# Value products after all the exponentials, in query-major form, and the rounding, gelu and last-stage orders that go with them

## The chip, the cores and the metric

The kernel runs on the 8 cores of one Trainium2 chip. Each core computes two of the 16 sequences on its own; the cores exchange nothing. The metric is device time in microseconds of the slowest core, lower is better.

## What is computed

A transformer layer on x of 16 x 2048 x 1024: attention with 16 heads of width 64 in 4 key/value groups, then a feed-forward block whose weights are rounded to three values and whose activations are rounded to 8 bits. The reference, cut to what matters:

```python
xn = layernorm(layernorm(x))                 # eps 1e-5, then 1e-6
q = layernorm(xn @ Wq, per head)             # 16 heads x 64
k, v = split(xn @ Wkv)                       # 4 groups x 64 each
k = layernorm(k, per head)
attn = softmax(q @ k.T / 8)                  # 2048 x 2048 for each head
x = x + (attn @ v) @ Wout
# feed-forward, w1 4096 x 1024, w2 1024 x 4096
def quant_act(x):  s = 127 / clip(max|x|, 1e-5); return clip(round(x*s), -128, 127) / s
def quant_weight(w): s = clip(mean|w|, 1e-5);    return clip(round(w/s), -1, 1) * s
h = gelu(quant_act(layernorm(x)) @ quant_weight(w1).T)
x = x + quant_act(h) @ quant_weight(w2).T
```

## The kernel before

Everything is written for each engine by hand, with semaphores between them: sP counts for PE, sV for DVE, sA for ACT, sS2 and sE for the score matmuls and exponentials of the attention core, and the d... ones for DMA. `VS` and `AS` make DVE or ACT wait for its own instruction. `barrier()` makes SP, PE, DVE and ACT wait for all the counts reached so far. SP starts every DMA; GpSimd does nothing after its first four memsets. Each piece given to an engine is a body of its own, and in the trace ScalarE loads an activation table at the start of nearly every body that uses it.

The stages of a core are, in order: casting of the attention weights and the rounding of w1 (`w_mean`, `w_tern`); for each of the two sequences layer norm (`ln12_phase`), projections, normalization of the heads (`headln_phase`), the largest key norm (`mk2_phase`), the attention core (`attn_core_phase`) and the output projection (`wout_phase`); then layer norm and rounding of activations (`ln3_quant_phase`), first feed-forward product, gelu and rounding (`ffn1_phase`), rounding of w2, and the last product (`ffn2_phase`).

**Attention core.** For each chunk c of two heads ACT squares the queries (L742). For each head hp DVE scales the queries by 1/8 into qt65 (L752), and PE and DVE take turns four times (L760, L768) to make row 64 of qt65, a bias by which the exponential needs no running maximum. Then come two blocks of 1024 queries each (qb); a sequence has 32 blocks, and i numbers them. In a block, for 16 key tiles kt, PE multiplies keys and queries into one of two score buffers (L812, two matmuls of 512 columns), ACT takes the exponential into one of four slots of pslab (L786), and two tiles later PE multiplies the values with it (`pv_pair`, L798): the values, 65 wide with a column of ones, are stationary and 512 columns of pslab move, so that the result ps_FM is 65x1024, its last row the softmax sum. At the end DVE takes the reciprocal of that one row (L830, two halves), copies the 64 others out (L834), SP sends the reciprocal to DRAM and back to 64 partitions, and DVE multiplies (L862) one block later. The first `pv_pair` of the next block waits for the copies.

**Rounding.** In `ln3_quant_phase` and `ffn1_phase` DVE scales, adds 128, casts to an integer and back, and repairs the cast with passes that compare the remainder with 0.5 and -0.5. In `ffn1_phase` a block of 512 tokens first runs 32 products; DVE evicts them (L1162) into four tiles of 128x4096. For each tile ACT then applies gelu (L1173), and DVE takes the maximum (L1180), scales (L1190) and rounds in four slices of 1024 (L1194 to L1199). The last pass writes bf16 with the offset of 129 still in it; PE transposes the tile in four rounds (L1209), DVE copying each out (L1217).

**Last stage.** `ffn2_phase` takes the offset out again: PE sums the columns of w2 (L1258), and ACT adds -129 times that sum as a bias (L1298) when it evicts a product (L1288). The block's outputs go to four DMAs; the next block's 4 MB load (hqin, L1279) is started by SP right behind them.

**Normalization.** One over the square root is Ln, then Exp with scale -1/2, on ACT, in the layer norms (L423, L424 and L1029, L1030) and the head norms (L597, L598).

## Time and profile before

| | |
|---|---|
| median of 2 runs | 8446.82 us (8439.07 to 8454.58) |
| profiled execution | 8485.04 us, span of its slowest core (core 7) 8483.5 us |
| spans of the 8 cores | 8410.2 to 8483.5 us |
| mean granted clock of the cores | 0.659 to 0.667 |
| PE matmul busy | 3805.1 us, 45% |
| DVE busy | 3257.0 us, 38% |
| ACT busy | 1958.5 us, 23% |
| the chain that ended last, by engine | PE 35%, DVE 34%, ACT 15%, DMA 8% |

Times are microseconds unless marked ns. L and a number is a line of the kernel before. A busy share is over the whole span, so it mixes stages with different limits. The granted clock is TensorE's, as a share of 2.4 GHz; 0.50 is the 1.2 GHz level.

### The profile page before, as it was taken

The numbers are of one execution on the slowest core, as the hardware profiler recorded it, in microseconds if no ns is written. First come the engines' busy times: TensorE is split into PE (matmuls) and PEld (weight loads), VectorE is DVE, ScalarE is ACT, GpSimd is POOL, SyncE is SP. The second block draws the span as 40 slices with busy tenths as digits, with TensorE's granted clock in tenths as the row PEclk, the third lists the DMA queues.
The fourth block names the chain that finished last, engine by engine and source line by source line (L and its number), as shares of the span: only waits on it lengthen the run. The fifth ranks groups of instructions, "written<-read, shape, count | busy, mean of one in ns | idle before, by whom it ended". The sixth has DMA issues, their size and how long they took to land.

```text
span 8483.5 us, 45646 instructions; the slowest of 8 cores (8410.2 to 8483.5 us)
## 1 busy us (share of the span) xinstructions
PE 3805.1 (45%) x13312; PEld 1439.7 (17%) x13312; DVE 3257.0 (38%) x4015; ACT 1958.5 (23%) x2197; POOL 0.2 (0%) x4
## 2 busy tenths in 40 slices
PE   4315375666664365566665400222233333035555
PEld 0000121122221121122222100111111111012222
DVE  0341413233331223333332167666666666740000
ACT  1102220455543230255553211000000000001111
POOL 0000000000000000000000000000000000000000
PEclk8657565676666585567776555655666666568778
DMA  4233100000001100000000110111111111211221
GB/s 160 93 115 116 43 0 0 5 8 9 8 9 45 60 18 0 2 9 8 9 8 23 48 45 32 57 50 45 49 36 60 60 60 60 69 65 67 79 79 57
DMA packets 125661, 374.77 MB, mean 44 GB/s; under 512 B 9241, under 2 KB 75166, under 8 KB 119282
## 3 DMA queue, kind: packets, MB, share of 16 engines
q1 hardware_dynamic: 125426, 371.86, 13.1%
q8 instruction: 121, 1.98, 0.1%
q14 instruction: 114, 0.93, 0.0%
HBM read 296.07 MB, written 75.76 MB: 44 GB/s over the span
## 4 chain that ended last, share of the span: by engine, by line
PE 35%; DVE 34%; ACT 15%; DMA 8%; issue 6%; DVEq 1%; SPq 0%; ACTq 0%
ACT pslab L786 8%; PE ps_F L1288 6%; PE ps_F L1149 5%; DVE rlrow L830 5%; PE pss L274 4%; PE ps_S L812 2%; PE ps_FM L798 2%; PE ps_W L900 2%; PE ps_qn L760 2%; DVE htile L1196 2%; DVE hflt L1197 2%; DVE hqtm L1199 2%; PE ps_mu L618 2%; DMA w1tb<-scr_w1t 2%; DVE colmisc L1180 2%
## 5 line engine op out<-in xcount | busy, mean ns | idle before, releaser
L786 ACT ACTIVATE pslab<-ps_S 128x1024 bf16<-128x1024 f32 x1024 | 992.1, 1022 | 283.7 <-PE ps_S L812 278.2
L830 DVE RECIPROCAL rlrow<-ps_FM 1x512 f32<-1x512 f32 x128 | 429.0, 3352 | 1178.8 <-PE ps_FM L798 1171.8
L812 PE MATMUL ps_S<-qt,kt 65*128 65x512 bf16 x2048 | 729.5, 449 | 156.9 <-ACT pslab L786 121.5
L798 PE MATMUL ps_FM<-pslab,vaug 128*65 128x512 bf16 x2048 | 703.0, 432 | 169.6 <-DVE aostg L834 149.1
L1209 PE MATMUL ps_trH<-s_idb,hqtm 128*128 128x128 bf16 x1024 | 129.4, 306 | 1101.4 <-DVE colmisc L1202 1000.2
L1288 PE MATMUL ps_F<-hqin,w2tb 128*128 128x512 bf16 x2048 | 487.8, 399 | 264.5 <-DMA hqin<-scr_hq 264.5
L274 PE MATMUL pss<-wab,s_onescolf 128*1 128x512 f32 x512 | 310.4, 756 | 544.5 <-ACT wab L254 407.9
L1149 PE MATMUL ps_F<-w1tb,yi_fm 128*128 128x512 bf16 x2048 | 460.4, 388 | 139.1 <-DMA w1tb<-scr_w1t 138.9
L760 PE MATMUL ps_qn<-qsq,s_bo 128*65 128x512 f32 x256 | 232.1, 1007 | 374.6 <-DVE qt L768 325.1
L1173 ACT ACT_TABLE_LOAD x32 | 41.1, 1283 | 1546.8 <-DVE htile L1162 1546.3
L1298 ACT ACT_TABLE_LOAD x64 | 82.1, 1283 | 1186.6 <-PE ps_F L1288 1186.6
L1162 DVE TENSOR_SCALAR htile<-ps_F,c1c 128x512 f32<-128x512 f32 x256 | 192.3, 751 | 407.5 <-PE ps_F L1149 407.5
L1318 DVE COPY oasm<-ps_F2T 128x512 f32<-128x512 f32 x64 | 44.3, 692 | 748.7 <-PE ps_F2T L1308 748.7
L798 PEld LDWEIGHTS ps_FM<-pslab,vaug 128*65 128x65 bf16 x2048 | 243.8, 125 | 501.5 <-issue 360.3
L1288 PEld LDWEIGHTS ps_F<-hqin,w2tb 128*128 128x128 bf16 x2048 | 209.6, 103 | 520.4 <-issue 312.3
L1209 PEld LDWEIGHTS ps_trH<-s_idb,hqtm 128*128 128x128 bf16 x1024 | 99.0, 137 | 1133.7 <-issue 1133.7
L900 PE MATMUL ps_W<-ao_b,wout_b 128*128 128x512 bf16 x512 | 210.3, 585 | 176.5 <-DMA scr_x<-x2asm 144.6
L812 PEld LDWEIGHTS ps_S<-qt,kt 65*128 65x128 bf16 x2048 | 184.7, 108 | 601.6 <-issue 568.6
L1103 PE MATMUL ps_tr<-s_idb,f_yib 128*128 128x128 bf16 x256 | 32.4, 306 | 545.8 <-DVE f_yib L1087 545.8
L1149 PEld LDWEIGHTS ps_F<-w1tb,yi_fm 128*128 128x128 bf16 x2048 | 203.0, 100 | 394.8 <-issue 167.6
L786 ACT ACT_TABLE_LOAD x64 | 82.1, 1283 | 682.6 <-PE ps_S L812 682.6
L254 ACT ACTIVATE wab<-wst 128x1024 f32<-128x1024 f32 (+1 forms) x80 | 125.4, 1568 | 348.9 <-PE pss L274 346.6
(186 smaller groups left out, 4588.3 us busy)
## 6 DMA issues: line engine op xcount, KB each, us to landing
w1tb<-scr_w1t SPq DMA_DIRECT2D x64, 1024.0 KB, 6.2
wst<-w1t SPq DMA_DIRECT2D x24, 2048.0 KB, 8.4
wst<-w2t SPq DMA_DIRECT2D x96, 512.0 KB, 3.8
xstage<-x SPq DMA_DIRECT2D x64, 512.0 KB, 4.0
scr_hq<-hqfm SPq DMA_DIRECT2D x8, 4096.0 KB, 14.5
hqin<-scr_hq SPq DMA_DIRECT2D x8, 4096.0 KB
rlb<-scr_rl SPq DMA_DIRECT2D x64, 256.0 KB, 3.5
scr_x<-x2asm SPq DMA_DIRECT2D x32, 512.0 KB, 2.8
```

The lines of the kernel that those rows point to most:

```text
L274: ins = q.matmul(out=pss[:], lhsT=onescolf[:], rhs=wab[:, 512 * s:512 * (s + 1)], start=(r == 0 and s == 0), stop=(r == rows - 1 and s == ...
L618: q.matmul(out=psmu[:, 512 * s:512 * (s + 1)], lhsT=sel[:, 128 * c:128 * (c + 1)], rhs=sums[:, 1024 * H + 512 * s:1024 * H + 512 * (s + 1) ...
L760: sP.inc(q.matmul(out=psn[:], lhsT=bo65[:, 65 * hp:65 * (hp + 1)], rhs=qsq[:, 512 * quarter:512 * (quarter + 1)], start=True, stop=True))
L786: sE.inc(q.activation(out=pslab[:, 1024 * (gl % 4):1024 * (gl % 4 + 1)], in_=psS[kt % 2][:], func=AF.Exp))
L798: ins = q.matmul(out=psFM[:, 512 * s:512 * (s + 1)], lhsT=vaug[:, 1040 * g + 65 * j: 1040 * g + 65 * (j + 1)], rhs=pslab[:, 1024 * (gl % 4 ...
L812: ins = q.matmul(out=psS[kt % 2][:, 512 * s:512 * (s + 1)], lhsT=kt65[:, N * g + 128 * kt: N * g + 128 * (kt + 1)], rhs=qt65[hb][:, 1024 * ...
L830: VS(q, q.reciprocal(out=rlrow[0:1, 1024 * ph + 512 * s:1024 * ph + 512 * (s + 1)], in_=psFM[64:65, 512 * s:512 * (s + 1)]))
L900: ins = q.matmul(out=psW[:, half:half + 512], lhsT=wout_b[:, D * ic + 128 * dc: D * ic + 128 * (dc + 1)], rhs=ao_b[:, N * ic + 512 * tb: N ...
L1149: ins = q.matmul(out=psF[:, half:half + 512], lhsT=yi_fm[:, NSEQ * N * ic + 128 * tg: NSEQ * N * ic + 128 * (tg + 1)], rhs=w1tb[:, HID * b ...
L1162: sV.inc(q.tensor_scalar(out=htile[:, HID * tt + 512 * hb: HID * tt + 512 * (hb + 1)], in0=psF[:, half:half + 512], scalar1=c1c[:, tg:tg + 1],
L1209: ins = q.transpose(out=pstr[:, 128 * j:128 * (j + 1)], in_=hqtm[:, 128 * hc:128 * (hc + 1)], identity=idb[:])
L1288: ins = q.matmul(out=psF[:, half:half + 512], lhsT=w2tb[:, 1024 * hc + 128 * dc: 1024 * hc + 128 * (dc + 1)], rhs=hqin[:, 512 * hc:512 * ( ...
```

## The change

In the attention core each block now does its 16 score tiles and exponentials first, into 16 slots of pslab. Then, for each of eight tiles of 128 queries, PE adds up 16 matmuls in which the exponentials are stationary (128x128) and the 65 value columns move; the result is 128x65 in one PSUM buffer. DVE takes the reciprocal of its last column and multiplies the other 64 by it into ao_tm. The next chain waits for that. When a chunk of two heads is done, PE transposes its 16 tiles of ao_tm in two rounds and DVE copies them into ao_b. The row of reciprocals, its way through DRAM and the product with the broadcast are gone, and so are the semaphores sS2, sE, dRa and dRb. DVE's query scaling waits for all of PE's work given so far, and so does Square.

In all three normalizations Ln and Exp become Sqrt on ACT and a reciprocal on DVE; in the head norms that is one more DVE operation on 16x2048 or 4x2048, in the layer norms it takes the place of a copy. Both roundings have one more comparison pass, with 1.5. In `ffn1_phase` a subtraction of 129 per slice is added, and each gelu waits for all of DVE's work given so far (sV.n) instead of the last eviction of its own tile. In `ffn2_phase` the column sums and the bias are gone, the eviction is a plain copy, and each block ends with a barrier, in place of waits that let the next block's load start earlier. The diff, cut to its core:

```diff
-                AS(q, q.activation(out=colmisc[:, 4:5], in_=colmisc[:, 3:4], func=AF.Ln))
-                AS(q, q.activation(out=colmisc[:, 4:5], in_=colmisc[:, 4:5], func=AF.Exp,
-                                   scale=nhalfcol[:, 0:1]))
+                AS(q, q.activation(out=colmisc[:, 4:5], in_=colmisc[:, 3:4], func=AF.Sqrt))
...
-                VS(q, q.tensor_copy(out=colmisc[:, 5:6], in_=colmisc[:, 4:5]))
+                VS(q, q.reciprocal(out=colmisc[:, 5:6], in_=colmisc[:, 4:5]))
...
-            AS(q, q.activation(out=sumsq[:], in_=sumsq[:], func=AF.Ln))
-            sA.inc(q.activation(out=sumsq[:], in_=sumsq[:], func=AF.Exp,
-                                scale=nhalfcol[0:nhd, 0:1]))
+            sA.inc(q.activation(out=sumsq[:], in_=sumsq[:], func=AF.Sqrt))
 
         @blk.vector
         def _(q):
             q.wait_ge(sA.h, ba + 1)
+            VS(q, q.reciprocal(out=sumsq[:], in_=sumsq[:]))
             sV.inc(q.tensor_copy(out=qsq[0:nhd, 0:N], in_=sumsq[:]))
...
-        psFM = st.enter_context(nc.psum_tensor(_u("ps_FM"), [65, 1024], F32))
+        psPV = st.enter_context(nc.psum_tensor(_u("ps_PV"), [128, 65], F32))
...
-                def _(q, c=c, hp=hp, hb=hb):
-                    if c > 0:
-                        q.wait_ge(sS2.h, s2v(4 * (c - 1) + 2 * hp + 1, 15))
+                def _(q, c=c, hp=hp, hb=hb, tgt=sP.n):
+                    q.wait_ge(sP.h, tgt)
...
                 for qb in range(2):
-                    i = 4 * c + 2 * hp + qb
-                    ph = i % 2
-                    coords[i] = (c, hp, qb)
-
...
+                    bpS, baE = sP.n, sA.n
 
                     @blk.tensor
-                    def _(q, g=g, hb=hb, qb=qb, i=i, bvq=bvq, evp=drain_rec[i - 1]):
...
+                    def _(q, g=g, hb=hb, qb=qb, bvq=bvq, baE=baE):
                         q.wait_ge(sV.h, bvq)
                         for kt in range(16):
-                            gprev = 16 * i + kt - 2
-                            if gprev >= 0:
-                                q.wait_ge(sE.h, e0 + gprev + 1)
+                            q.wait_ge(sA.h, baE + max(0, kt - 1))
                             for s in range(2):
                                 ins = q.matmul(
                                     out=psS[kt % 2][:, 512 * s:512 * (s + 1)],
                                     lhsT=kt65[:, N * g + 128 * kt: N * g + 128 * (kt + 1)],
                                     rhs=qt65[hb][:, 1024 * qb + 512 * s: 1024 * qb + 512 * (s + 1)],
                                     start=True, stop=True)
-                            sS2.inc(ins)
-                            if kt >= 2:
-                                pv_pair(kt - 2)
...
+                            sP.inc(ins)
+
+                    @blk.scalar
+                    def _(q, bpS=bpS):
+                        for kt in range(16):
+                            q.wait_ge(sP.h, bpS + kt + 1)
+                            sA.inc(q.activation(out=pslab[:, 1024 * kt:1024 * (kt + 1)],
+                                                in_=psS[kt % 2][:], func=AF.Exp))
+                    baE2 = sA.n
+
+                    for qt in range(8):
+                        @blk.tensor
+                        def _(q, g=g, qt=qt, baE2=baE2, tgtV=sV.n):
+                            q.wait_ge(sA.h, baE2)
+                            q.wait_ge(sV.h, tgtV)
+                            for kc in range(16):
+                                ins = q.matmul(
+                                    out=psPV[:],
+                                    lhsT=pslab[:, 1024 * kc + 128 * qt: 1024 * kc + 128 * (qt + 1)],
+                                    rhs=vaug[:, 1040 * g + 65 * kc: 1040 * g + 65 * (kc + 1)],
+                                    start=(kc == 0), stop=(kc == 15))
+                            sP.inc(ins)
+
                         @blk.vector
...
+                        def _(q, hp=hp, qb=qb, qt=qt, tgt=sP.n):
+                            q.wait_ge(sP.h, tgt)
+                            VS(q, q.reciprocal(out=colmisc[:, 8:9], in_=psPV[:, 64:65]))
+                            qtg = 8 * qb + qt
+                            sV.inc(q.tensor_scalar(
+                                out=ao_tm[:, 128 * qtg + 64 * hp: 128 * qtg + 64 * (hp + 1)],
+                                in0=psPV[:, 0:64], scalar1=colmisc[:, 8:9],
+                                scalar2=None, op0=OP.mult))
+
+            for half in range(2):
+                @blk.tensor
+                def _(q, half=half, tgt=sV.n):
+                    q.wait_ge(sV.h, tgt)
+                    for j in range(8):
+                        qtg = 8 * half + j
+                        ins = q.transpose(out=psTR[:, 128 * j:128 * (j + 1)],
+                                          in_=ao_tm[:, 128 * qtg:128 * (qtg + 1)],
+                                          identity=idb[:])
+                    sP.inc(ins)
+
+                @blk.vector
+                def _(q, c=c, half=half, tgt=sP.n):
+                    q.wait_ge(sP.h, tgt)
+                    sV.inc(q.tensor_copy(
+                        out=ao_b[:, N * c + 1024 * half: N * c + 1024 * (half + 1)],
+                        in_=psTR[:]))
+
+                @blk.tensor
+                def _(q, tgt=sV.n):
+                    q.wait_ge(sV.h, tgt)
...
-        pslab = core_sc.enter_context(nc.sbuf_tensor(_u("pslab"), [128, 4 * 1024], BF16))
-        attn_core_phase(b, pslab)
+        pslab = core_sc.enter_context(nc.sbuf_tensor(_u("pslab"), [128, 16 * 1024], BF16))
+        ao_tm = core_sc.enter_context(nc.sbuf_tensor(_u("ao_tm"), [128, 16 * 128], BF16))
+        attn_core_phase(b, pslab, ao_tm)
...
+                VS(q, q.scalar_tensor_tensor(out=yjunk[:, 0:D], in0=ytmp[:], scalar=1.5,
+                                             in1=yjunk[:, 0:D], op0=OP.is_gt, op1=OP.add))
...
-                def _(q, tt=tt, tgt=bv + 4 * 7 + tt + 1):
+                def _(q, tt=tt, tgt=sV.n):
...
-                        VS(q, q.scalar_tensor_tensor(out=hqtm[:, 1024 * sl:1024 * (sl + 1)],
-                                                     in0=hs, scalar=-0.5,
+                        VS(q, q.scalar_tensor_tensor(out=hflt[:], in0=hs, scalar=1.5,
+                                                     in1=hflt[:], op0=OP.is_gt, op1=OP.add))
+                        VS(q, q.scalar_tensor_tensor(out=hflt[:], in0=hs, scalar=-0.5,
                                                      in1=hflt[:], op0=OP.is_ge, op1=OP.add))
+                        VS(q, q.tensor_scalar(out=hqtm[:, 1024 * sl:1024 * (sl + 1)], in0=hflt[:],
+                                              scalar1=129.0, scalar2=None, op0=OP.subtract))
                     sV.inc(q.tensor_copy(out=colmisc[:, 15:16], in_=colmisc[:, 7:8]))
...
-                    sA.inc(q.activation(out=wsc[:, half:half + 512],
-                                        in_=psF[:, half:half + 512],
-                                        func=AF.Identity, bias=w2cs[:, dc:dc + 1]))
+                    sA.inc(q.copy(out=wsc[:, half:half + 512], in_=psF[:, half:half + 512]))
...
-            y_done = dO.n
-            st_done = sV.n
-        barrier()
+            barrier()
         st.close()
```

## Rows read from the trace of the kernel before

**Rows 1.** Stages: us, busy us (count) of PE, PEld, DVE, ACT, POOL, clock, DMA, GB/s.

```profile
1541.80:2605.20 1063.40, 700.63 (x2176) 235.15 (x2176) 352.73 (x240) 564.71 (x560) 0.00 (x0) 0.71 0.03 8
5460.00:7290.00 1830.00, 589.84 (x3072) 301.91 (x3072) 1165.18 (x1248) 156.82 (x64) 0.00 (x0) 0.63 0.17 54
```

**Rows 2.** Timeline, an attention block: start, duration, engine, line, operation [idle before <-releaser].

```profile
1557.06 1.86 PE L812 MATMUL ps_S<-qt,kt 65*128 65x512 bf16 x4 [1.00 <-DVE qt L768]
...
1559.44 1.94 ACT L786 ACTIVATE pslab<-ps_S 128x1024 bf16<-128x1024 f32 x2
...
1560.61 1.01 PE L812 MATMUL ps_S<-qt,kt 65*128 65x512 bf16 x2 [1.69 <-ACT pslab L786]
...
1561.72 1.02 ACT L786 ACTIVATE pslab<-ps_S 128x1024 bf16<-128x1024 f32 x1 [0.34 <-PE ps_S L812]
...
1564.91 11.22 ACT L786 ACTIVATE pslab<-ps_S 128x1024 bf16<-128x1024 f32 x12 [0.46 <-PE ps_S L812]
...
1576.98 6.80 DVE L830 RECIPROCAL rlrow<-ps_FM 1x512 f32<-1x512 f32 x2 [20.07 <-PE ps_FM L798]
...
1585.31 1.03 PE L798 MATMUL ps_FM<-pslab,vaug 128*65 128x512 bf16 x2 [4.87 <-DVE aostg L834]
```

**Rows 3.** Timeline: a round of eight transposes, and the column sums of w2.

```profile
5554.37 1.01 PE L1209 MATMUL ps_trH<-s_idb,hqtm 128*128 128x128 bf16 x8 [1.05 <-DVE hqfm L1217]
...
7511.05 4.67 PE L1258 MATMUL ps_CS<-s_onescolb,w2tb 128*128 128x1 bf16 x170 [228.63 <-issue]
```

**Rows 4.** Timeline, the bias chain before an attention block.

```profile
1541.83 1.28 ACT L742 ACT_TABLE_LOAD   x1 [14.47 <-DVE mk L706]
...
1550.28 0.75 DVE L768 TENSOR_SCALAR qt<-ps_qn,mk 1x512 bf16<-1x512 f32 x1 [2.20 <-PE ps_qn L760]
...
1551.17 1.94 PE L760 MATMUL ps_qn<-qsq,s_bo 128*65 128x512 f32 x2 [1.00 <-DVE qt L768]
```

**Rows 5.** Groups by line: count | busy us, mean ns of one | idle before, releasers.

```profile
L830 DVE RECIPROCAL rlrow<-ps_FM 1x512 f32<-1x512 f32 x128 | 429.0, 3352 | 1178.8 <-PE ps_FM L798 1171.8 <-DVE rlrow L830 0.5
...
L1162 DVE TENSOR_SCALAR htile<-ps_F,c1c 128x512 f32<-128x512 f32 x256 | 192.3, 751 | 407.5 <-PE ps_F L1149 407.5
...
L1197 DVE SCALAR_TENSOR_TENSOR hflt<-htile,hflt 128x1024 f32<-128x1024 f32 x128 | 156.9, 1225 | 13.7 <-DVE htile L1196 0.5
...
L1173 ACT ACTIVATE htile<-htile 128x4096 f32<-128x4096 f32 x32 | 115.8, 3618 | 0.4
...
L1087 DVE TENSOR_SCALAR f_yib<-f_yjunk 128x1024 bf16<-128x1024 f32 x32 | 22.2, 694 | 3.4
...
L752 DVE TENSOR_SCALAR qt<-q_ln 64x2048 bf16<-64x2048 bf16 x32 | 22.0, 688 | 2.4 <-issue 1.4
...
L1030 ACT ACTIVATE colmisc<-colmisc,nhalfcol 128x1 f32<-128x1 f32 x32 | 9.4, 294 | 3.0 <-ACT colmisc L1029 0.2
...
L598 ACT ACTIVATE hl_sumsq<-hl_sumsq,nhalfcol 16x2048 f32<-16x2048 f32 (+1 forms) x4 | 8.0, 2001 | 0.4
...
L1258 PEld LDWEIGHTS ps_CS<-s_onescolb,w2tb 128*128 128x128 bf16 x256 | 7.0, 104 | 230.1 <-issue 230.1
...
L1187 DVE RECIPROCAL colmisc<-colmisc 128x1 f32<-128x1 f32 x32 | 5.0, 157 | 0.2 <-issue 0.2
...
L1188 DVE TENSOR_SCALAR colmisc<-colmisc 128x1 f32<-128x1 f32 x32 | 4.9, 154 | 3.8 <-DVE colmisc L1187 0.5
```

**Rows 6.** Timeline, DVE in the first feed-forward stage, a second tile's reduce.

```profile
5787.88 4.41 DVE L1180 TENSOR_REDUCE colmisc<-htile 128x1 f32<-128x4096 f32 x1
```

**Rows 7.** Timeline, SP at a block boundary of the last stage.

```profile
7639.12 0.38 SPq L1279 DMA_DIRECT2D hqin<-scr_hq  x1
```

**Rows 8.** Stages again: bias chain and block start, head norm, output projection.

```profile
1545.28:1563.00 17.72, 12.01 (x18) 2.54 (x19) 2.99 (x4) 4.25 (x4) 0.00 (x0) 0.50 0.00 1
1228.00:1231.00 3.00, 3.00 (x4) 1.02 (x4) 0.00 (x0) 0.00 (x0) 0.00 (x0) 0.50 0.00 0
2681.00:2684.00 3.00, 1.88 (x11) 1.17 (x12) 0.69 (x1) 0.96 (x2) 0.00 (x0) 1.00 0.00 0
```

169 lines of the change are left out of this document (20 added, 149 removed).

## The prediction

> **What bounds the kernel now.** I read the windows by stage first [rows 1]: the two attention cores take 1063.4 us each (the first is shown; the second spans 3531 to 4595 us), so 2127 us of the 8483.5 us span, and the first feed-forward stage 1830 us. In neither is an engine busy throughout: in the attention core PE is busy 700.63 us and ACT 564.71 us of 1063.40, so the order of work matters as much as its amount. Next the timeline of one attention block (16 key tiles for 1024 queries) [rows 2]. After a slow start the exponentials run back to back, 12 in 11.22 us, with score and value matmuls beneath them. Then the block ends badly: two reciprocals of one partition take 6.80 us, and the next block's value matmuls, at 1585.31, sat idle 4.87 us for the copy behind them. A block and its share of preparation cost 2127/64 = 33.2 us. For the small costs I took, in this order, the groups of instructions, the timelines around a bias chain, the quantizer and the last stage's block boundary, and last the granted clock by stage; they are named where they are used.
>
> **The change, step by step: the attention core.** It has 64 blocks. Now all 16 exponentials end before any value matmul, so their times add. The rearranged value product then has eight chains of 16 matmuls, each followed by a DVE reciprocal and multiply which PE waits for.
>
> Score part, at the 1.2 GHz level: from the first score matmul to the first exponential 1559.44 - 1557.06 = 2.38 us, table load included [rows 2]. With two score buffers, exponential k+2 follows exponential k by one score pair and two waits: 1561.72 - 1559.44 = 2.28 us per two. So 7 x 2.28 + 1.94 (the pair's row) = 17.9 us. PE goes on 0.15 us after an exponential's end (1560.61 against 1559.44 + 1.02). Sum 20.4 us.
>
> Value part: eight transposes of 128 columns take 1.01 us, their weight loads hidden [rows 3]; less 0.3 for the last one that is 0.10 to 0.107 apart, so 65 columns are 0.054 apart, and a chain of 16 is 15 x 0.054 + 0.24 (the last one's latency, an estimate from the 0.3 for 128 columns) = 1.05 us. To DVE 0.11: in the bias chain [rows 4] PE idles 1.00 us, of which DVE's row is 0.75 and the way back 1551.17 - 1551.03 = 0.14. The reciprocal of 128x1: 0.16 (157 ns in [rows 5], reading SBUF). The wait between dependent small operations: 0.12 (3.8 us in 32, in [rows 5]). The multiply of 128x64: 751 ns is for 512 columns, 448 fewer at about 1.04 ns leave 0.28. The period is 1.05 + 0.11 + 0.16 + 0.12 + 0.28 + 0.14 = 1.86 us, and seven periods and a chain make 14.1 us. A block is 34.5 us.
>
> Around it, per chunk of two heads: four blocks 138.0. Two bias chains of four quarters at 2.94 (1.94 + 1.00, [rows 4]): 23.6, unchanged in kind. Before the second: last reciprocal and multiply, the query scaling 0.69 [rows 5] and waits, 1.5. At the chunk's end two rounds of eight transposes and a 0.69 copy: from the last chain's end 0.67 + 0.14 + 1.01 + 0.11 + 0.69 + 0.25 + 1.01 = 3.9. Then, since Square waits for these transposes, its table load and itself before the first bias matmul, 3.4 (the load's 1.28 in [rows 4]). Sum 170.4 us, times 16 chunks 2727 us, against 2127: **+600 us**. What goes (6.80 of reciprocals, two copies, the broadcast through DRAM) is in the 2127. The DMA pairs removed were behind other work; SP carries nothing else in that stage.
>
> **First feed-forward stage.** DVE sets its second half alone [rows 6]. Per slice of 1024 one more comparison pass, 1.225 + 0.10 gap, and one 0.694 + 0.10 subtraction [rows 5]: 2.13 us, times 128 slices = 272. The gelu now waits for all that DVE was given before it. Before, the gelu of tile 1 lay under tile 0's quantizing. The reduce of a later tile follows at once, at 5787.88, with no idle time before it [rows 6]. Now DVE stands still for 0.10 + 1.28 + 3.62 + 0.10 plus the lost overlap 0.08 = 5.2 us in each of 32 tiles (the first tile's gelu lay beneath the last drains of the matmuls): 166; the load's 1.28 is that of [rows 4], the gelu's 3.62 in [rows 5]. Together **+438 us**. No cover is there: PE, SP and ACT have nothing to do in it.
>
> **Small edits.** Head normalization, four calls: Exp goes (2.0 [rows 5] and a 0.1 gap), a reciprocal of 16x2048 comes. The only long one is 1x512 at 3352 ns [rows 5], 6.25 ns an element, so 2048 take 12.95 us: +10.9 each, **+44**; below, a rate like a copy's 1.22 us would give -4. Layer norms, 64 tiles: the second ACT operation leaves a chain that DVE waits for (294 ns [rows 5] and its wait, 0.38) = -24; the reciprocal costs what the copy did, 157 for 154. The third quantizing pass in 32 tiles adds 1.33 each, +43. Net **+18**. No table load is added: before, a body pays one load at its start [rows 4] though it mixes functions. Last stage: the column sums go, 256 pairs from 7511.05 on with a DVE step and a barrier, -10 [rows 3]; the eviction is a copy of 586 ns for 687, PE waiting each time, -6 for 64. The barrier of each block makes the next 4 MB load wait for the last output to land: the load was issued at 7639.12 already behind the last of the block's four sums [rows 7], so a landing of about 3 us is exposed, less 0.8 of contention that goes (this load took 13.5 us to PE's start, the first one 12.7); 7 x 2.3 = +16. Net **0**.
>
> Sum 600 + 438 + 44 + 18 + 0 = +1100 us. On the profiled execution's 8485.0 that is 9585; it was 38 above the median, so on the median 8446.8 it is **9547 us**.
>
> **A rule on weight loads.** Of 256 pairs of a 128x128 bf16 load and a one-column matmul the first 170 took 4.67 us, 27.5 ns a pair [rows 3], though each load's own duration is 104 ns [rows 5]. The Trainium skill, "TensorE: Matmul & The Clock Gate", section "LDWEIGHTS (loading the stationary operand)", gives columns divided by 1.2 in ns, 107 for 128, and lets the contraction length not matter. By that rule loads would pace the chains at 107 ns instead of 54, 8192 x 0.053 = 434 us more, an estimate; the trace does not agree with it, and its 27.5 ns leave the sum as it is. The same page's section "Weight-path perf modes — Fast Weight Load (FWL) and DoubleRow" has a faster load for full bf16 weights.
>
> **Rivals.**
> A, the clock rises in the score part. The 66% busy bias chains and the block's first microseconds, dense at their end, stay at 0.50, as does a fully busy stretch on 16 partitions, while a stretch of the output projection has 1.00 at 63% busy [rows 8]. Score matmuls alone, on 65 partitions and about 75% busy, lie between. At the fast level exponentials set the pace, 0.935 each, 15.0 for 17.9 us: 64 x 2.9 = -188, giving 9359. If the value chains ran fast too (paced 0.0275 apart, last 0.2, so 0.61 for 1.05): another 512 x 0.44 = -225, 9134.
> B, weight loads are not hidden under 65-column matmuls: each pair takes 54 + 27.5 ns, so 8192 x 0.0275 = +225, 9772. For it: no bf16 row has a matmul of more than one column and fewer than 128. Against: transposes run at their column time.
> C, loads set the pace at their shown duration, 104 ns: 8192 x 0.05 = +410, 9957. Against: the pairs at 27.5 ns. The skill's rule on loads, above, speaks for it.
> D, Square and Sqrt change tables in every layer-norm tile: one exposed load for each of 64 tiles, +82, 9629. Before shows no such alternation.
> E, not slower: the value chains run under the exponentials, and the dense PE is granted the fast level. That saves 14.1 + 2.9 us a block, 64 x 17.0 = 1088, giving 8459. It decides once 14.6 us of a block vanish, which brings the sum within 2%. Against it stands the code: each chain waits for the sixteenth exponential.
>
> **How the numbers follow.** Forecast as summed 0.52; A in scores only 0.20; A in both 0.06; B 0.10; C 0.03; D 0.03; E 0.01; 0.05 for mixtures outside. The predicted time is the first. From 9340 (A in scores, and some of the reciprocal's lower bound) to 9780 (B) holds the first, A in scores, B and D, 0.85; an even mixture of a partly raised clock lies inside too. 2% is about what a measurement of this kernel can tell from no change; every case but E is over 8% above the time before: slower 0.98, within 2% 0.01, faster 0.01.
>
> **What would show it.** The attention stage at 1364 us a sequence; ACT idle about 14 us a block; score pairs every 1.14 us at a clock near 0.50; value matmuls 0.054 apart, chains 1.86 apart; DVE idle some 5 us on gelu in every tile; reciprocals of 16x2048 at 13 us. A chain period away from 1.86 by 0.2 moves 100 us. What would make the forecast wrong: a clock that rises, loads that show, or a DVE multiply from PSUM that costs more than its row's length says.

## The result, and the profile after

The changed kernel takes 9565.91 us (median of 11 runs, 9550.03 to 9583.36), the kernel before 8457.17 us (10 runs, 8439.07 to 8505.27). The ratio is 1.1293, 95% interval 1.1267 to 1.1319: slower, 19 us above the 9547 us forecast and inside its range. The profiled execution took 9583.84 us (span 9582.3 us, core 7) against the 9585 worked out for it. The 19 us come from the step from that execution to the median: the changed kernel's lay 18 us above its median, where the forecast had taken off the 38 us by which that of the kernel before lay above its own.

The stages, each from its first instruction to that of the next, on core 7 in both traces:

| stage | before | after | difference | forecast |
|---|---|---|---|---|
| attention core, two | 2125.3 | 2739.3 | +614.0 | +600 |
| first feed-forward stage | 1821.9 | 2256.4 | +434.5 | +438 |
| head normalization, two | 695.7 | 738.0 | +42.3 | +44 |
| layer norms, with the third rounding pass | 844.5 | 862.7 | +18.2 | +18 |
| second weight's rounding and sums | 250.0 | 239.8 | -10.2 | -10 |
| last stage | 950.3 | 959.0 | +8.7 | +10 |
| all else | 1795.8 | 1787.1 | -8.7 | 0 |
| span | 8483.5 | 9582.3 | +1098.8 | +1100 |

The forecast of the second weight's sums and of the last stage stands apart here as its terms did: the sums -10, the barrier +16 and the eviction -6.

The +614 is core 7's. In the kernel before, cores 4 to 7, and 6 and 7 most of all, have stretches of the attention stages at a third clock level, 0.81, here a window of core 7:

```profile
2045.80:2062.70 16.90, 14.05 (x53) 5.66 (x51) 3.15 (x1) 15.48 (x14) 0.00 (x0) 0.81 0.00 2
```

On cores 0 to 3, where no such stretch appears, the two attention stages take 2104 to 2106 us before and 2739 to 2741 us after, +635 us.

First the windows of the changed kernel, the view of [rows 1]: the score part of a block, its value part, the two attention stages.

```profile
1543.17:1563.50 20.33, 15.33 (x32) 2.31 (x32) 0.00 (x0) 16.79 (x17) 0.00 (x0) 0.50 0.00 1
1563.68:1577.80 14.12, 8.08 (x128) 7.15 (x129) 3.17 (x14) 0.00 (x0) 0.00 (x0) 0.50 0.01 2
1527.80:2896.30 1368.50, 894.47 (x5376) 337.41 (x5376) 185.16 (x608) 563.02 (x560) 0.00 (x0) 0.50 0.00 1
3876.30:5245.10 1368.80, 895.05 (x5376) 337.35 (x5376) 185.17 (x608) 563.76 (x560) 0.00 (x0) 0.50 0.00 1
```

The stage of [rows 1] had 1063.40 us and a clock of 0.71; now it has 1368.50 at 0.50, and ACT is busy about 564 us in both. In a block ACT works in the first 20.3 us only and not at all in the next 14.1. Then the timeline of that block, the view of [rows 2]:

```profile
1543.17 1.86 PE L752 MATMUL ps_S<-qt,kt 65*128 65x512 bf16 x4 [1.11 <-DVE qt L737]
...
1545.56 1.94 ACT L763 ACTIVATE pslab<-ps_S 128x1024 bf16<-128x1024 f32 x2
...
1547.83 1.94 ACT L763 ACTIVATE pslab<-ps_S 128x1024 bf16<-128x1024 f32 x2 [0.34 <-PE ps_S L752]
...
1561.49 1.94 ACT L763 ACTIVATE pslab<-ps_S 128x1024 bf16<-128x1024 f32 x2 [0.34 <-PE ps_S L752]
1563.68 1.04 PE L773 MATMUL ps_PV<-vaug,pslab 128*128 128x65 bf16 x16 [1.37 <-ACT pslab L763]
1565.18 0.17 DVE L783 RECIPROCAL colmisc<-ps_PV 128x1 f32<-128x1 f32 x1 [22.26 <-PE ps_PV L773]
1565.45 0.28 DVE L785 TENSOR_SCALAR ao_tm<-ps_PV,colmisc 128x64 bf16<-128x64 f32 x1
1565.88 1.04 PE L773 MATMUL ps_PV<-vaug,pslab 128*128 128x65 bf16 x16 [1.16 <-DVE ao_tm L785]
...
1567.73 1.04 PE L773 MATMUL ps_PV<-vaug,pslab 128*128 128x65 bf16 x16 [0.81 <-DVE ao_tm L785]
...
1577.83 1.90 PE L752 MATMUL ps_S<-qt,kt 65*128 65x512 bf16 x4
...
1578.95 1.28 ACT L763 ACT_TABLE_LOAD   x1 [15.53 <-PE ps_S L752]
```

One pair of exponentials follows the other by 2.28 us, with ACT idle 0.34 in each: the last pair begins 15.93 us, seven times that, after the first (1561.49 - 1545.56). One value chain follows the other by 1.85 us (1567.73 - 1565.88), of which PE is idle 0.81 for DVE. The next block starts 34.66 us after this one. Last the groups by line that answer to [rows 5]:

```profile
L773 PE MATMUL ps_PV<-vaug,pslab 128*128 128x65 bf16 x8192 | 531.4, 242 | 457.5 <-DVE ao_tm L785 369.7 <-ACT pslab L763 87.8
...
L1130 DVE SCALAR_TENSOR_TENSOR hflt<-htile,hflt 128x1024 f32<-128x1024 f32 x128 | 156.8, 1225 | 13.7 <-DVE hflt L1128 0.5
...
L1111 DVE TENSOR_REDUCE colmisc<-htile 128x1 f32<-128x4096 f32 x32 | 141.4, 4419 | 162.8 <-ACT htile L1104 162.8
...
L1134 DVE TENSOR_SCALAR hqtm<-hflt 128x1024 bf16<-128x1024 f32 x128 | 88.9, 694 | 13.9 <-DVE hflt L1132 0.5
...
L591 DVE RECIPROCAL hl_sumsq<-hl_sumsq 16x2048 f32<-16x2048 f32 (+1 forms) x4 | 51.8, 12941 | 13.5 <-ACT hl_sumsq L586 13.5
```

PE waits for DVE between chains 369.7 us in all. DVE waits for gelu 162.8 us, 5.09 in each of 32 tiles, and has two passes more per slice, of 1225 ns (L1130) and 694 ns (L1134). The four reciprocals of the head norms, two of 16x2048 and two of 4x2048, take 12.94 us each.

### The profile page after: what moved, and what is told of

Same layout as the page of the kernel before. It is cut to its first block, busy times and chain, and to the rows that moved or that the text cites. A ratio compares the mean times of both kernels' runs of the same rounds, so it can differ in the third digit from the quotient of the medians.

```text
span 9582.3 us, 59063 instructions; the slowest of 8 cores (9511.4 to 9582.3 us)
## 1 busy us (share of the span) xinstructions
PE 4202.6 (44%) x19456; PEld 1644.4 (17%) x19456; DVE 3261.9 (34%) x5041; ACT 1926.4 (20%) x2129; POOL 0.2 (0%) x4
## 4 chain that ended last, share of the span: by engine, by line
PE 39%; DVE 31%; ACT 14%; issue 8%; DMA 7%; DVEq 1%; SPq 0%; ACTq 0%
ACT pslab L763 6%; PE ps_PV L773 6%; PE ps_S L752 5%; PE ps_F L1200 5%; PE ps_F L1080 5%; PE pss L265 3%; PE ps_qn L730 3%; PE ps_W L830 2%; DVE hflt L1128 2%; DVE htile L1127 2%; DVE hflt L1130 2%; DVE hflt L1132 2%; PE ps_mu L606 2%; DVE colmisc L1111 1%; DMA w1tb<-scr_w1t 1%
## 5 line engine op out<-in xcount | busy, mean ns | idle before, releaser
L752 PE MATMUL ps_S<-qt,kt 65*128 65x512 bf16 x2048 | 983.5, 610 | 280.2 <-ACT pslab L763 243.8
L783 DVE RECIPROCAL colmisc<-ps_PV 128x1 f32<-128x1 f32 x512 | 86.3, 169 | 1950.2 <-PE ps_PV L773 1950.2
L773 PE MATMUL ps_PV<-vaug,pslab 128*128 128x65 bf16 x8192 | 531.4, 242 | 457.5 <-DVE ao_tm L785 369.7
L773 PEld LDWEIGHTS ps_PV<-vaug,pslab 128*128 128x128 bf16 x8192 | 462.9, 129 | 573.2 <-issue 573.2
L752 PEld LDWEIGHTS ps_S<-qt,kt 65*128 65x128 bf16 x2048 | 151.9, 108 | 1109.4 <-issue 1109.4
L737 DVE TENSOR_SCALAR qt<-ps_qn,mk 1x512 bf16<-1x512 f32 x128 | 95.8, 748 | 314.3 <-PE ps_qn L730 314.3
```

Source lines behind the costliest of these rows:

```text
L752: ins = q.matmul(out=psS[kt % 2][:, 512 * s:512 * (s + 1)], lhsT=kt65[:, N * g + 128 * kt: N * g + 128 * (kt + 1)], rhs=qt65[hb][:, 1024 * ...
L773: ins = q.matmul(out=psPV[:], lhsT=pslab[:, 1024 * kc + 128 * qt: 1024 * kc + 128 * (qt + 1)], rhs=vaug[:, 1040 * g + 65 * kc: 1040 * g + ...
```

## Experiments

The first seven start from the changed kernel, the last five from the kernel before. All times are medians; a ratio is to the kernel before in the same runs.

**The old attention core in the changed kernel.** Do the parts add up?

```diff
-    def attn_core_phase(b, pslab, ao_tm):
...
+    def attn_core_phase(b, pslab):
...
```

The function is that of the kernel before, whole, with the semaphores and the row in DRAM that it needs.

> The changed kernel with only the attention core (and its semaphores and its row of reciprocals through DRAM) put back as before. If the stages' costs add, as my sum took it, this run is 614 us below the changed kernel, what the two traces show for the two attention stages (2 x 1369.4 against 1064.5 and 1060.8): 9566 - 614 = 8952 us, ratio to before 1.059. The attention stages are back at about 1064 us with a mean granted clock of 0.71, and nothing else moves. Rival: part of the loss sits between the stages (barriers, clock, code loading), then this run stays above 9000.

Measured: 8957.79 us (8944.75 to 8992.54), ratio 1.0578 (1.0558 to 1.0598). The core is worth 9565.9 - 8957.8 = 608 us by medians and 614 by the stages. That leaves the rest of the change 501 us by medians, for 485 by the other rows of the table and 500 in the forecast. So the parts add up.

**Gelu waits for the last eviction again.** The wait at L1104.

```diff
-                def _(q, tt=tt, tgt=sV.n):
+                def _(q, tt=tt, tgt=bv + 4 * 7 + tt + 1):
```

> The changed kernel with only the gelu's wait put back: it waits for its own tile's last eviction, not for all of DVE's work so far. My account: DVE no longer stands idle 5.1 us in each of 32 tiles, 9566 - 166 = 9400 us, ratio 1.111 to 1.112, and the idle time before the maximum over 4096 columns falls from 162.8 us to near 0. Rival: that idle time was only the place where another wait showed, and comes back before the transposes; then the time stays within 30 us of 9566.

Measured: 9404.56 us (9390.56 to 9421.12), ratio 1.1112 (1.1091 to 1.1132), 161 us less. The groups by line of this kernel have the idle time before the same reduce:

```profile
L1111 DVE TENSOR_REDUCE colmisc<-htile 128x1 f32<-128x4096 f32 x32 | 141.1, 4410 | 0.3 <-ACT htile L1104 0.3
```

162.8 us have become 0.3. The wait was that whole term.

**Two DVE passes less.** In `ffn1_phase` the comparison with 1.5 and the subtraction of 129 are left out, and the comparison with -0.5 writes the result itself, so the rounding isn't the reference's.

```diff
-                        VS(q, q.scalar_tensor_tensor(out=hflt[:], in0=hs, scalar=1.5,
-                                                     in1=hflt[:], op0=OP.is_gt, op1=OP.add))
-                        VS(q, q.scalar_tensor_tensor(out=hflt[:], in0=hs, scalar=-0.5,
+                        VS(q, q.scalar_tensor_tensor(out=hqtm[:, 1024 * sl:1024 * (sl + 1)],
+                                                     in0=hs, scalar=-0.5,
                                                      in1=hflt[:], op0=OP.is_ge, op1=OP.add))
-                        VS(q, q.tensor_scalar(out=hqtm[:, 1024 * sl:1024 * (sl + 1)], in0=hflt[:],
-                                              scalar1=129.0, scalar2=None, op0=OP.subtract))
```

> The changed kernel without the two added passes per slice in the first feed-forward stage. It leaves out the comparison with 1.5 and the subtraction of 129, so the offset stays in the rounded activations and the last product is off by it. My account: 128 x (1.225 + 0.10 + 0.694 + 0.10) = 272 us less, 9294 us, ratio 1.099. Rival: DVE is not alone on the path there and part of it was hidden under transposes or the store of 4 MB; then less than 200 us come back.

Measured: 9284.82 us (9284.54 to 9312.90), ratio 1.0978 (1.0956 to 1.0999), 281 us less; the stage itself is 270.6 us shorter in the traces, and the other 10 are spread over the rest. Undone one at a time, the passes (270.6 us) and the wait (163.6 us in the stage) are worth together 434 us of the stage's 434.5.

**Ln and Exp in the head norms again.**

```diff
-            sA.inc(q.activation(out=sumsq[:], in_=sumsq[:], func=AF.Sqrt))
+            AS(q, q.activation(out=sumsq[:], in_=sumsq[:], func=AF.Ln))
+            sA.inc(q.activation(out=sumsq[:], in_=sumsq[:], func=AF.Exp,
+                                scale=nhalfcol[0:nhd, 0:1]))
...
-            VS(q, q.reciprocal(out=sumsq[:], in_=sumsq[:]))
```

> The changed kernel with one part undone: the head norms (four times in the program) take Ln and Exp again in place of Sqrt and the reciprocal of 16x2048. The theory on record gave this part +44 us, and the stages of the two traces differ by 42.3 us there; the reciprocal itself shows 12.94 us, four of them 51.8 us. Expected by that: 9566 - 43 = 9523 us, with the layer norms and all else where they are. Rival: with Ln and Exp beside the Sqrt of the layer norms and of the last pass, tables are loaded in more places (82 us of loads was the price of rival D of the prediction): then the gain is smaller than 43 us and the run stands above 9540 us.

Measured: 9519.72 us (9502.63 to 9522.91), ratio 1.1250 (1.1214 to 1.1285), 46 us less. The rival with more table loads is out: its run would have stood above 9540.

**Value chains on 17 columns.** Of the 65 value columns 48 are left out, and DVE's multiply reads one column 64 times, so the output isn't the reference's; counts, loads and waits are as in the changed kernel.

```diff
-                                    out=psPV[:],
+                                    out=psPV[:, 48:65],
...
-                                    rhs=vaug[:, 1040 * g + 65 * kc: 1040 * g + 65 * (kc + 1)],
+                                    rhs=vaug[:, 1040 * g + 65 * kc + 48: 1040 * g + 65 * (kc + 1)],
...
-                                in0=psPV[:, 0:64], scalar1=colmisc[:, 8:9],
+                                in0=psPV[:, 48:49].to_broadcast([128, 64]), scalar1=colmisc[:, 8:9],
```

> The changed kernel with value chains of 17 moving columns instead of 65 (it leaves out 48 of the 64 value columns, so the attention output is wrong). It asks what sets the 54 ns from one value matmul to the next. If the columns do, they would need 14 ns, and the pace falls to what the load of 128x128 weights allows, 27.5 ns by the column sums of before: a chain of 16 takes 0.61 instead of 1.04 us, 512 x 0.43 = 220 us less, about 9350. If issue or load sets 54 ns, nothing moves (9540 to 9600).

Measured: 9334.66 us, a single run. In the timeline of a block a chain begins 1.39 us after the other and not 1.85:

```profile
1565.79 0.58 PE L773 MATMUL ps_PV<-vaug,pslab 128*128 128x17 bf16 x16 [0.81 <-DVE ao_tm L785]
...
1567.18 0.58 PE L773 MATMUL ps_PV<-vaug,pslab 128*128 128x17 bf16 x16 [0.81 <-DVE ao_tm L785]
```

The idle 0.81 is the same, and 16 matmuls take 0.58 us for 1.04: 512 chains by 0.46 are 236 us, the two attention stages are 234 us shorter and the run 231. So it is the moving columns that set 54 ns, and not the weight loads, of which there are as many in both kernels: pairs of a 128x128 load and a matmul fit in less than 0.58/16 = 36 ns. In the Trainium skill, "TensorE: Matmul & The Clock Gate", section "LDWEIGHTS (loading the stationary operand)", a load of 128 columns takes 107 ns; as a pace of such pairs the trace doesn't agree with it. Rivals B and C are out.

**Two PSUM buffers for the value chains**, in two banks, and two columns for the reciprocals; a chain waits for the drain of the one before last.

```diff
-                        def _(q, g=g, qt=qt, baE2=baE2, tgtV=sV.n):
+                        def _(q, g=g, qt=qt, baE2=baE2, tgtV=drained[-2]):
...
-                                    out=psPV[:],
+                                    out=psPV[:, 512 * (qt % 2):512 * (qt % 2) + 65],
```

> The changed kernel with two PSUM buffers for the value chains, so that a chain waits for the DVE drain of the chain before the last, not of the last. Theory 1, the round trip over DVE costs 0.81 us of PE idle in each chain: the chains follow each other at 16 x 0.054 = 0.87 us instead of 1.85, 7 x 0.98 x 64 = 440 us less, 9126 us (ratio 1.079) at a clock that stays at 0.50. Theory 2, denser work in these chains also brings PE to its fast level: then DVE sets the pace (0.17 + 0.12 + 0.28 and the waits, about 0.7), 64 x 8.0 = 515 less, 9050 us, and the granted clock of the attention stage rises over 0.55. Theory 3, the chains are bound by loads or issue on PE and the wait costs nothing: within 30 us of 9566.

Measured: 9059.05 us (9046.55 to 9078.67), ratio 1.0705 (1.0683 to 1.0727), 507 us less. Taking the hand-over to DVE out of the chains gave more than the 369.7 us that PE was idle for it. First a row of this kernel's timeline, the value part of one block:

```profile
1585.84 6.75 PE L774 MATMUL ps_PV<-vaug,pslab 128*128 128x65 bf16 x128 [1.37 <-ACT pslab L764]
```

Without stops between chains the 128 matmuls take 6.75 us. Then windows: of the block before it the score part, the value part in three pieces, the next block's start and what follows, and last the value part of the row above in two pieces.

```profile
1541.50:1558.90 17.40, 13.48 (x28) 1.92 (x28) 0.00 (x0) 14.91 (x16) 0.00 (x0) 0.50 0.00 1
1559.00:1561.20 2.20, 1.92 (x32) 1.78 (x33) 0.57 (x3) 0.00 (x0) 0.00 (x0) 0.50 0.00 0
1561.20:1563.00 1.80, 1.70 (x32) 1.60 (x32) 0.75 (x4) 0.00 (x0) 0.00 (x0) 0.64 0.01 5
1563.00:1565.70 2.70, 2.47 (x63) 2.24 (x64) 1.60 (x8) 0.00 (x0) 0.00 (x0) 1.00 0.03 6
1565.70:1568.90 3.20, 1.09 (x12) 0.38 (x9) 0.66 (x3) 2.47 (x3) 0.00 (x0) 1.00 0.00 0
1568.90:1580.00 11.10, 9.61 (x21) 1.45 (x22) 0.00 (x0) 9.68 (x10) 0.00 (x0) 0.52 0.00 0
...
1585.90:1589.70 3.80, 3.80 (x68) 3.67 (x69) 1.36 (x6) 0.00 (x0) 0.00 (x0) 0.50 0.00 0
1589.90:1592.50 2.60, 2.36 (x61) 2.02 (x57) 1.64 (x7) 0.00 (x0) 0.00 (x0) 1.00 0.02 6
```

The clock rises inside each of the two value parts, now dense, and falls again in the next score part; over all 64 value parts its mean lies between 0.57 and 0.79. The mean over the first attention stage is 0.59. At the lower clock throughout 9126 us was expected, with a rising clock 9050 and a mean over 0.55: it is the second that came. How the 67 us under 9126 divide among scores, values and bias was not worked out.

**Value matmuls beneath the exponentials.** Behind each score pair PE adds the key tile before last to eight accumulators (query-major, as in the change); two matmuls of zeros open their banks. One reciprocal and one multiply drain a block. The bias chain stays where the change has it, at the start of each head.

```diff
+                            for qt in range(8):
+                                ins = q.matmul(
+                                    out=psPV[:, 128 * qt:128 * qt + 65],
+                                    lhsT=pslab[:, 1024 * (j % 4) + 128 * qt:
+                                               1024 * (j % 4) + 128 * (qt + 1)],
+                                    rhs=vaug[:, 1040 * g + 65 * j: 1040 * g + 65 * (j + 1)],
+                                    start=False, stop=(j == 15 and qt % 4 == 3))
```

> The changed kernel with the value matmuls of key tile kt-2 issued behind the scores of key tile kt, as before, but still query-major: eight groups of 128x65 add up side by side in two PSUM banks, one reciprocal of 128x8 and one multiply drain a block. This is my case E, done in fact. If what costs is that exponentials and value products do not overlap, a block falls from 34.7 us to about 2.4 + 16.5 + 1.2 = 20 us when dense work brings PE to its fast level within a block (key tiles then 0.935 us apart), 64 x 14.5 = 930 less, 8640 us, ratio 1.021. If the clock stays at 0.50 a key tile takes 2 x 0.427 + 8 x 0.054 = 1.29 us and the block 24.5 us: 64 x 10 = 650 less, 8916 us, ratio 1.054. If query-major matmuls are slow in themselves, it stays over 9200.

Measured: 8990.26 us (8987.87 to 8997.68), ratio 1.0647 (1.0625 to 1.0668): 576 us less than the change, yet above both expected numbers. The windows: a bias chain, a dense stretch, the whole stage.

```profile
1539.00:1554.00 15.00, 7.79 (x9) 1.24 (x10) 3.91 (x6) 2.82 (x2) 0.00 (x0) 0.50 0.00 0
...
1560.00:1575.00 15.00, 15.00 (x111) 8.30 (x110) 0.00 (x0) 11.39 (x12) 0.00 (x0) 0.50 0.00 1
...
1539.00:2613.00 1074.00, 864.36 (x5440) 417.77 (x5440) 98.31 (x161) 586.60 (x560) 0.00 (x0) 0.51 0.00 1
```

PE is busy 15.00 of 15 us and stays at 0.50; it is now PE and not ACT that sets the pace, two key tiles in 2.72 us. The rival of a rising clock fails here. A block takes 25.2 us (drains at 1579.39 and 1604.55). The run is 74 us, 1.2 a block, above the higher number. Two terms of that size stand outside its working: the two matmuls of zeros, 1.06 us a block at this clock, and key tiles 1.36 us apart where 1.29 was put, 16 x 0.07 = 1.1 us a block. Which of them it is was not tried.

**One stream per sequence.** The kernel before with the same interleaving, but the bias chains of the next head, the next Square (now on DVE) and the transposes of the last chunk placed between key tiles, so that nothing stops at the end of a block or head. Each engine has one body for the whole stage, so ScalarE no longer loads a table at each block.

```diff
+            for step in range(32 if not last else 2):
+                u = 32 * h + step
+                if not last:
+                    smm(u)
+                    exp(u)
+                if u >= 2:
+                    pv(u - 2)
...
+                if h + 1 < NH2 and step in (5, 11, 20, 26):
+                    k = (5, 11, 20, 26).index(step)
+                    psn_mm(h + 1, k)
+                    bias(h + 1, k)
```

> The kernel before with another attention core: query-major value products interleaved as in the run before, and all 32 blocks of a sequence in one stream: the next head's bias matmuls and its scaling, the transposes and the drains are placed between key tiles, ACT does nothing but exponentials. Theory: what bounds the attention stage is then ACT, 512 exponentials at 0.935 = 479 us and some 25 us at the ends a sequence, against 1063: 2 x 558 less, about 7340 us, ratio 0.868, with a granted clock near 1.0. If PE falls back to its 1.2 GHz level it is the bound, 512 x (1.29 + 0.1) = 712 us a sequence: about 7760, ratio 0.918. If the block ends cost as before (the drain of the accumulators stalls PE), some 4 us for each of 64 blocks come on top, 7600.

Measured: 7478.95 us (7463.56 to 7508.35), ratio 0.8859 (0.8833 to 0.8884). The windows of this kernel, of the stage's start, the stretch behind it, a later one and the whole stage:

```profile
1508.60:1529.60 21.00, 10.49 (x12) 1.47 (x10) 8.11 (x16) 0.00 (x0) 0.00 (x0) 0.50 0.00 0
1529.60:1550.00 20.40, 15.87 (x113) 7.00 (x114) 2.94 (x4) 12.86 (x13) 0.00 (x0) 0.70 0.00 1
1550.00:1600.00 50.00, 43.31 (x491) 24.69 (x493) 10.24 (x15) 44.41 (x47) 0.00 (x0) 1.00 0.01 1
...
1508.60:2084.00 575.40, 487.82 (x5408) 276.20 (x5439) 118.72 (x179) 485.85 (x513) 0.00 (x0) 0.97 0.01 1
```

And a row of its timeline:

```profile
1544.31 5.65 ACT L795 ACTIVATE pslab<-ps_S 128x1024 bf16<-128x1024 f32 x6 [0.30 <-PE ps_S L766]
```

The clock rises and stays up, ACT runs six exponentials in 5.65 us, 0.94 each, and the stage takes 568 us, 573 in the second sequence, for [rows 1]'s 1063; the window of 575 begins 10.6 us ahead of its first instruction (1519.24). ACT is busy in 485.85 of the 575.40. The missing 90 us are the first 21.0, half of them of the stage ahead, the 7.5 idle of the next 20.4, and some 60 in gaps like the 5.6 of the stretch of 50 (50.00 - 44.41), of which the timeline shows those behind a bias matmul. Per sequence the expectation had some 504 us and the stage takes 568 to 573: that is why 7340 was not reached.

**The same with Sqrt and reciprocal in the layer norms**, as the change has them.

```diff
-                AS(q, q.activation(out=colmisc[:, 4:5], in_=colmisc[:, 3:4], func=AF.Ln))
-                AS(q, q.activation(out=colmisc[:, 4:5], in_=colmisc[:, 4:5], func=AF.Exp,
-                                   scale=nhalfcol[:, 0:1]))
+                AS(q, q.activation(out=colmisc[:, 4:5], in_=colmisc[:, 3:4], func=AF.Sqrt))
...
-                VS(q, q.tensor_copy(out=colmisc[:, 5:6], in_=colmisc[:, 4:5]))
+                VS(q, q.reciprocal(out=colmisc[:, 5:6], in_=colmisc[:, 4:5]))
```

> The run before with the layer norms of the change (Sqrt on ACT and a reciprocal on DVE in place of Ln, Exp and a copy). The traces of before and after show the first norm 5.6 and 6.4 us shorter per sequence and my working gave 0.38 us for each of 64 tiles: 24 us less than the run before, about 7316 us. The rival case D (tables changed in every tile) would make it 82 us longer instead.

Measured: 7471.16 us (7454.65 to 7476.54), ratio 0.8842 (0.8824 to 0.8859). On the slowest cores of the two traces the layer-norm stages are 6.4, 6.4 and 9.8 us shorter, 22.6 in all against the 24; by medians it is 8 us, which the spread of the two (15 us between fastest and median) doesn't tell from 24. Rival D's 82 us of table loads are excluded. This is the fastest version, 972 us under the kernel before in the same runs (8443 us).

**Do stops hold the clock down?** The interleaved kernel and the one-stream kernel do the same matmuls at 0.51 and 0.97. Three runs add stops to the latter. First a stop before each block: PE finishes the block's values and waits for its drain.

```diff
+        def stops(u):
+            return 0 < u < 32 * NH2 and u % 16 == 0
...
+               + ([("drain", u // 16 - 1)] if stops(u) else []), emit)
```

> The version with one stream per sequence (e8_pipelined, 7479 us, profiled 7468.8 us) with one thing added: before the first key tile of each block of 16, TensorE first does the last two value groups and then waits until VectorE has drained the block. The instructions are the same. In e8 ScalarE's exponentials stand 0.94 us apart and the granted clock of the two attention stages is 0.97 and 0.95; in e5_interleaved, with the same interleaving but a stop at each block or head, they stand 1.36 us apart at 0.50 to 0.52. Theory: it is the stops that keep the clock at its lower level. Then a block takes 16 x 1.36 + some 3 us as in e5 (25.2 us measured there), 64 blocks 1612 us instead of 1164 us, and the run takes 7479 + 448 = 7927 us at a granted clock of 0.5 to 0.6 in the stage. Rival: what kept e5 low was the long stop of each head, in which TensorE makes the bias (15 us without an exponential), and stops of 3 us don't matter: the clock stays above 0.9, the stops alone cost 62 x 3 = 186 us, and the run takes 7665 us.

Measured: 7706.49 us (7699.07 to 7713.92), ratio 0.9112 (0.9075 to 0.9149). Then with a stop at every fourth block only (`u % 64 == 0`):

> As e10_stop_block, but the stop stands only before every fourth block (once a chunk, 14 stops in all). If stops only cost their own 3 us: 7479 + 14 x 3 = 7521 us at the clock of e8. If each stop sends the clock to its lower level until it is raised again, a stop costs the key tiles at 1.36 instead of 0.94 us until then: in e8 the first rise came about 30 us after the stage began, some 22 key tiles, 9 us more a stop, 7479 + 14 x 12 = 7647 us. If it stayed low for good: 7927 - 48 x 3 = 7783 us.

Measured: 7511.69 us (7510.50 to 7512.88), ratio 0.8881 (0.8847 to 0.8916). Last a stop at each block, and in that of each head its four bias steps too:

```diff
+            if h and not last:
+                for k in range(4):
+                    psn_mm(h, k)
+                    bias(h, k)
```

> e10_stop_block (7706 us; clock 0.85 to 0.89 in the attention stages, a stop costs about 3.9 us) with its other difference from e5_interleaved put back too: at the start of each head, after the drain, TensorE makes the bias of that head (four matmuls of 512 columns in float32, each followed by VectorE's 0.75 us on one partition) and only then the first scores, so that each head has one stop in which nothing else runs. Same instructions, no other stops. If the clock stays as in e10: a matmul takes 1.06 us and a round of matmul, wait, VectorE and wait some 2.1 us, 30 heads x 8.4 us = 252 us more, 7706 + 252 = 7958 us. If the long stop is what holds the clock at its lower level: a round is 2.95 us and exponentials stand 1.36 us apart, as in e5; a head took about 64 us there from bias to bias (1542.1 to 1606.4), 32 heads 2058 us, against 1464 us in the attention stages of e10 (705.6 + 698.7 us plus the last copies): 7706 + 620 = 8326 us, at a granted clock near 0.5 in the stage. A run between the two would mean that the clock is raised in some heads and not in others.

Measured: 8117.94 us (8115.88 to 8120.00), ratio 0.9604 (0.9574 to 0.9634). Windows of the kernel with a stop a block, two long ones and then three that follow one another around a block's end:

```profile
1600.00:1800.00 200.00, 167.05 (x1624) 90.29 (x1623) 33.43 (x49) 149.10 (x155) 0.00 (x0) 0.86 0.00 1
1800.00:2000.00 200.00, 163.18 (x1647) 90.33 (x1646) 35.01 (x52) 148.78 (x155) 0.00 (x0) 0.89 0.01 1
...
1731.20:1748.20 17.00, 13.24 (x158) 7.81 (x156) 3.78 (x6) 13.12 (x14) 0.00 (x0) 1.00 0.00 1
1748.20:1751.60 3.40, 3.40 (x24) 1.79 (x22) 0.00 (x0) 2.28 (x3) 0.00 (x0) 0.50 0.00 0
1751.60:1768.60 17.00, 13.17 (x146) 7.33 (x145) 4.89 (x6) 13.24 (x15) 0.00 (x0) 1.00 0.00 1
```

and of the one with the long stops: most of a block, the next block, and two stretches from the first scores of the next head on.

```profile
1547.40:1560.90 13.50, 10.50 (x136) 6.53 (x135) 0.90 (x2) 11.38 (x13) 0.00 (x0) 1.00 0.01 1
1562.80:1583.00 20.20, 19.81 (x156) 11.30 (x157) 0.00 (x0) 15.07 (x15) 0.00 (x0) 0.50 0.00 1
...
1596.40:1663.30 66.90, 58.36 (x369) 28.27 (x370) 8.21 (x11) 36.69 (x37) 0.00 (x0) 0.50 0.00 1
1663.50:1677.00 13.50, 10.56 (x144) 6.87 (x142) 2.28 (x4) 11.03 (x12) 0.00 (x0) 1.00 0.01 1
```

By medians a stop costs (7706 - 7479)/62 = 3.7 us, and with one in four 33 us for 14 stops, 2.3 each; by the attention stages of the traces it is 3.7 and 3.1. So neither the theory of a clock held down by every stop (7927) nor that of a clock that stays down for good (7783) holds. But a drain's stop does lose the clock: in both traces it falls to 0.50 behind each one, here at 1748.2, PE having waited 1.26 us for DVE before 1745.97. It is back at 1.00 after 3 to 10 us (once a sequence after 38, with a stop a block), mostly well under the 30 us of the expectation, and the mean stays at 0.85 with a stop a block and 0.94 with one a chunk.

The long stops give 412 us more, between the 252 of a clock that stays up and the 620 of one that stays down. The mean clock is 0.56 in the first attention stage and 0.69 in the second. In the first it is at 1.00 for 13.7 us out of every 116, two heads. That the added bias chains, in which PE and DVE take turns for some 12 us, cost clock is shown by the edit. How they do it is not: the fall again comes behind a drain's stop, at 1561.0, and the whole next block stays at 0.50 with PE busy 19.81 of 20.20 us and no chain ahead of it, where the kernel without the chains was up again 3 to 10 us after a stop. Whether it is the turns or the length of such a stop was not tried. Nor do the chains decide it alone: the kernel before has them at each head too, and its clock comes up in each of the 32 blocks of the first attention stage (mean 0.71). And this kernel's attention stages, 937 and 862 us, are still shorter than the interleaved kernel's 1075 and 1080 with the same chains; the table load of 1.28 us at each block there and its separate bodies were not tried apart.

## Why the prediction was right

**Attention: right in mechanism and nearly in size**, +614 for +600. The score part was put at 20.4 us and took 20.51 (1563.68 - 1543.17): 2.39 to the first exponential, 15.93 and 1.94, as summed, and PE goes on 0.25 and not 0.15 us after the last. The chain period was put at 1.86 and is 1.85, but the first is 2.20, which gives seven periods 13.3 us and the next block its start 14.15 us after the first chain (14.1). The block is 34.66 us for 34.5, 10 us over 64 blocks. The chunk is 1369.6/8 = 171.2 us for 170.4, and 16 times 0.8 are the 13 us that were short; with four blocks 0.64 too long, next to nothing is left for what lies around them. The last matmul's latency, the one term with an estimate in it, held: 16 take 1.04 us for 1.05. What was taken off, 2127 us, was core 7's with its stretches at 0.81; against the cores without them the change costs 635 us, and the forecast is 35 short.

**The total is closer than its terms.** The span grew by 1098.8 us for 1100 because the +14 of attention met -9 in stages that the change doesn't touch and -4 in the first feed-forward stage. That is luck; the terms themselves, within 14 us of 600 and 4 of 438, are not.

**The clock came out as chosen**, among cases of which the rows of before decided none: 0.50 through both stages, so rival A's two versions (9359, 9134) fail. With a chance of 0.26 given to them this was in part luck. What the choice rested on, score matmuls about 75% busy between stretches at either level, does not carry it: fully busy stretches stay at 0.50 in the interleaved kernel. For the value parts it was the turns of PE and DVE: with two buffers, the edit that takes PE's waits for DVE out, the clock rises in each of them. For the score parts no run shows what it would take.

**First feed-forward stage**, +434.5 for +438: 270.6 for 272 by leaving the passes out, 163 for 166 by undoing the wait. The wait was put at 5.2 us a tile and is 5.09.

**Small edits.** The reciprocal of the head norms was taken at 12.95 us by the rate per element of a row on one partition, and takes 12.94 on 16 partitions and on 4 (two of the four calls are 4x2048): its time goes by the elements of a partition. Head norms +42.3 for +44. The two layer norms ahead of the projections lost 5.7 and 6.4 us for 6 each, and the third stage, with its 32 tiles and the added pass, took +30.2 for 43 - 12 = +31. In the last stage the timeline of the changed kernel shows SP at a block boundary, where [rows 7] had it at once:

```profile
8727.33 0.34 SPq L1241 DMA_DIRECT2D y<-oasm  x1
8730.11 0.32 SPq L1190 DMA_DIRECT2D hqin<-scr_hq  x1
...
8742.57 2.72 PE L1200 MATMUL ps_F<-hqin,w2tb 128*128 128x512 bf16 x6 [36.58 <-DMA hqin<-scr_hq]
```

The load is issued 2.8 us after the last output (put at 3), and PE starts 12.5 us after it (12.7). The stage took 8.7 us more for +10, so its small terms did not hide a large one.

**The other rivals.** B and C fall with the 17 columns, D with the layer norms' times in two kernels. E, the values under the exponentials with a fast clock, could not be in this code, whose chains wait for the sixteenth exponential. Built for itself it depends on the stops: the attention stage takes 1075 us with the change's bias chains and bodies, 568 in one stream without any stop. The whole runs, 8990 and 7479 us, differ by the rest of the change too, some 500 us.

## What to carry to other kernels

A product whose operand must all be ready before it starts adds its time to the work that makes it; count the period of such a chain as work, way there, consumer and way back (here 1.04, 0.11, 0.55 and 0.15 us); a second buffer takes nearly all but the first away (507 us here). Look for the places where TensorE takes turns with another engine: with the same matmuls, having those turns and the drains under the main stream and not between its parts is worth 8118 - 7479 = 639 us, part of it because the clock stays up. A wait on "everything issued so far" is one line and cost 163 us, for nothing that needed it.
